# Adding beta to the input rows by an accumulating transfer, with eight input tiles, in programs without loops

## The chip, the cores and the metric

The kernel runs on one core of one Trainium2 chip. The metric is the time of one execution on the device in microseconds (us); lower is better. The engines of the core work through programs of their own and meet at semaphores: PE (TensorE) multiplies matrices and transposes, DVE (VectorE) does elementwise work and statistics, ACT (ScalarE) activations, POOL (GpSimd) small operations and the DMAs with an index, SP (SyncE) issues the plain DMAs.

## The reference

x has 50,000 rows of 128 float32 numbers, and there are 12,500 edges (src, dst) with 128 attributes each, sorted by dst. Two layers:

```python
h = relu(layernorm(x))
u = segment_sum(h[src], dst) + segment_sum(edge_attr, dst)
out = relu(u @ W1 + b1) @ W2 + b2 + h
x = x + layernorm(out) * gamma + beta          # layer 0

h = relu(layernorm(x))                          # layer 1
msg = silu(concat(h[src], edge_attr) @ mw1 + mb1)
agg = segment_sum(msg, dst)
x = x + h + silu(concat(h, agg) @ uw1 + ub1) @ uw2 + ub2
```

What is computed with beta is one sum per element of x: x + beta, and later + normalised row * gamma.

## The kernel before, in words

**Tiling.** A group is 7 x 128 = 896 rows, held as a tile of 128 partitions by 7 rows by 128 numbers (3584 bytes a partition, 448 KB). There are 84 groups: 14 of kind SRC (rows of x gathered by src), 14 of kind DST (gathered by dst), and 56 DENSE groups that cover x in order. They are worked in the order: first edge stage, SRC and DENSE in turn (groups 0 to 27); 4 DENSE; second edge stage, DST and DENSE in turn (32 to 59); DENSE for the rest (60 to 83). After group 83 come the updates of the rows that edges point to; messages are made in between, from tick 64 on.

**Ticks.** The five programs are written in ticks. In tick s an engine does something for group s, something else for group s-1, s-2, s-4 and so on, always in the same order. SP and POOL fetch the rows of group s+3 in tick s. DVE in tick s computes statistics of group s (L1218), its part of three rsqrt chains for the ticks before (`chain`, L1173), adds the aggregate or a constant row to group s-2 (L1229 to L1234), adds beta to the input rows of group s-1 (L1238), multiplies group s-4 by gamma (L1241), takes statistics of group s-2, sums up group s-4 as x1 = work + x_beta (L1260), and takes the statistics of that; then come a copy for the dense part (L1290), the sum y (L1283) and, for DST groups, eight comparisons (L388). ACT normalises: group s (L928), s-2 (L955), s-4 (L1007), seven instructions each, with hidden tiles and silu between.

**POOL.** Its program is one queue. In every second tick of the edge stages it gathers the rows of group s+3: index copy, a tiny operation that takes the waits (L409), and seven indirect DMAs of 128 rows (L842). In the ticks between it writes (L865) or reads (L881) the slot map with seven more. In the second edge stage it also adds two tiles (L851); in the message stage (ticks 65 to 78) it gathers message rows, seven DMAs a tick (L900); at the end it scatters the updated rows to out (L553). Before its first gather it waits for the constants to be loaded (L825).

**Rings.** The input tiles X are a ring of four, x_beta XB is another. So the fetch of group s+3 waits in tick s for h_done and x_beta of group s-1, that is, for ACT's and DVE's last read of the tile. `ready` is the semaphore that DVE sets at the end of its setup (L706); ACT and PE begin behind it.

**Loops.** Stretches of steady ticks run as hardware loops over a body of four ticks (`plan` L50, `run` L150): ticks 12 to 23, 40 to 55, 68 to 75, and 8 ticks of the updates. Counts of waits there come from registers.

## Time and profile before

| | us |
|---|---|
| median of 3 runs (lowest, highest) | 1236.09 (1235.67, 1238.7) |
| the profiled execution | 1235.22 |
| its span | 1233.4 |
| DVE busy | 1052.3 (85%) |
| PE busy | 904.6 (73%) |
| ACT busy | 877.6 (71%) |
| POOL busy | 768.3 (62%) |
| DMA queues, share of 16 engines | 38.8% plain, 6.4% issued by POOL |

The share of an engine is an average over stages with different limits. POOL's busy time leaves out the 0.30 us between two of its DMAs, which is named "issue" in the rows. The stages in the span: setup until 23 us; first edge stage until about 326 us; four dense ticks; second edge stage until about 728 us; dense ticks; messages from 802 us; the last group leaves DVE at about 1045 us; then updates, with the scatter to out from 1091 us.

### The profile page before, as it was taken

Reading aid. Unit: us, or ns where it says so; the run is one execution under the profiler, and the core shown is the slowest. Engines: PE = TensorE matmul, PEld = TensorE weight load, DVE = VectorE, ACT = ScalarE, POOL = GpSimd, SP = SyncE. Lnnn points to the kernel's source line nnn. Section 1 sums busy time; section 2 is a strip of 40 time slices with the busy share of each in tenths; the row PEclk is TensorE's granted clock in tenths of the full one; section 3 lists DMA queues with packets and bytes.
Section 4 is the critical chain, followed back from the end, with each engine's and each line's share of the span. In section 5 each row is a group of like instructions: output and inputs, shape, how many; then the busy total and the mean of one; then the engine's idle time right before and its main releaser. Section 6 shows DMA issues by size and latency. Waiting matters only on the chain. (4 is left out here: it accounts for less than half of the span.)

```text
span 1233.4 us, 18083 instructions
## 1 busy us (share of the span) xinstructions
PE 904.6 (73%) x4673; PEld 623.6 (51%) x4673; DVE 1052.3 (85%) x2831; ACT 877.6 (71%) x1976; POOL 768.3 (62%) x809
## 2 busy tenths in 40 slices
PE   1315654667658998899888985478988877999990
PEld 1213343344435665666656662236656644677770
DVE  4599899999998889999999999999999999444430
ACT  0468778888878778887888887889999977321210
POOL 5878888888437756888788751187777100047775
PEclk9956677676768999999999996679999989999995
DMA  4465465454443223443334322455666313467730
GB/s 138 65 120 129 110 165 147 134 175 140 124 165 112 86 78 121 145 165 107 111 113 144 133 82 105 142 174 178 202 197 226 129 60 114 162 231 233 244 125 31
DMA packets 72489, 171.52 MB, mean 139 GB/s; under 512 B 19635, under 2 KB 26315, under 8 KB 72418
## 3 DMA queue, kind: packets, MB, share of 16 engines
q1 hardware_dynamic: 53602, 151.21, 38.8%
q0 software_dynamic: 18816, 19.51, 6.4%
q8 instruction: 27, 0.44, 0.1%
q14 instruction: 44, 0.36, 0.1%
HBM read 105.95 MB, written 71.03 MB: 143 GB/s over the span
## 5 line engine op out<-in xcount | busy, mean ns | idle before, releaser
L928 ACT ACTIVATE work<-x_in,minus_mean_rstd,rstd 128x128 f32<-128x128 f32 x588 | 235.1, 481 | 114.7 <-DVE minus_mean_rstd L1204 114.6
L842 POOL DMA_INDIRECT x_in<-in_x,gather_index x196 | 234.4, 1196 | 60.2 <-issue 59.0
L1007 ACT ACTIVATE h<-x,minus_mean_rstd,rstd 128x128 f32<-128x128 f32 x588 | 234.6, 483 | 0.0
L955 ACT ACTIVATE work<-work,minus_mean_rstd,rstd 128x128 f32<-128x128 f32 x588 | 234.3, 481 | 0.0
L1127 PE MATMUL ps<-h1T,UW 128*128 128x512 f32 x224 | 124.8, 690 | 79.9 <-DVE h1T L1290 79.9
L275 DVE BATCH_NORM_STATS2 stats<-x_in 128x6 f32<-128x256 f32 x336 | 141.3, 424 | 22.4 <-DMA x_in<-in_x,gather_index 22.1
L1095 PE MATMUL ps<-ident,h 128*128 128x128 f32 x392 | 64.7, 315 | 109.9 <-ACT h L1007 109.6
L881 POOL DMA_INDIRECT map_value<-slot_of_node_scratch,map_index x98 | 123.7, 1262 | 28.8 <-issue 28.8
L275 DVE BATCH_NORM_STATS2 stats<-work 128x6 f32<-128x256 f32 x336 | 140.5, 419 | 0.0
L865 POOL DMA_INDIRECT slot_of_node_scratch<-map_value,map_index x98 | 122.2, 1247 | 27.8 <-issue 27.3
L1044 PE MATMUL ps<-uT,W 128*128 128x512 f32 x224 | 99.9, 569 | 36.6 <-ACT hidden L941 28.0
L275 DVE BATCH_NORM_STATS2 stats<-x 128x6 f32<-128x256 f32 x336 | 119.4, 418 | 2.9
L1082 PE MATMUL ps<-h,ident 128*128 128x512 f32 x224 | 116.6, 650 | 0.0
L1127 PEld LDWEIGHTS ps<-h1T,UW 128*128 128x128 f32 x224 | 47.4, 229 | 133.0 <-DVE h1T L1290 92.9
L553 POOL DMA_INDIRECT out<-msg_h,gather_index x98 | 96.8, 988 | 28.0 <-issue 26.5
L1086 PEld LDWEIGHTS ps<-UW,silu 128*128 128x128 f32 x784 | 104.5, 205 | 18.6 <-issue 6.7
L1095 PEld LDWEIGHTS ps<-ident,h 128*128 128x128 f32 x392 | 52.6, 163 | 114.0 <-ACT h L1007 91.7
L1086 PE MATMUL ps<-UW,silu 128*128 128x128 f32 x784 | 103.1, 286 | 0.0
L1057 PE MATMUL ps<-W,hidden 128*128 128x128 f32 x784 | 93.5, 277 | 0.0
L1057 PEld LDWEIGHTS ps<-W,hidden 128*128 128x128 f32 x784 | 89.7, 192 | 5.2 <-issue 5.2
L990 ACT ACTIVATE silu<-ps,UB 128x896 f32<-128x896 f32 x56 | 56.2, 1004 | 48.6 <-PE ps L1127 40.2
L1238 DVE TENSOR_TENSOR x_beta<-x_in,beta_row 128x896 f32<-128x896 f32 x84 | 90.8, 1081 | 0.0
(110 smaller groups left out, 1848.5 us busy)
## 6 DMA issues: line engine op xcount, KB each, us to landing
x_in<-in_x SPq DMA_DIRECT2D x56, 448.0 KB, 4.1
out<-y SPq DMA_DIRECT2D x56, 448.0 KB
key_row<-in_keys SPq DMA_DIRECT2D x28, 448.0 KB, 5.8
e_in<-in_e SPq DMA_DIRECT2D x14, 448.0 KB, 4.8
v_scratch<-v SPq DMA_DIRECT2D x14, 448.0 KB, 5.5
edge_part_scratch<-hidden SPq DMA_DIRECT2D x14, 448.0 KB, 6.3
h_src_scratch<-h SPq DMA_DIRECT2D x14, 448.0 KB
v_window<-v_scratch SPq DMA_DIRECT2D x14, 448.0 KB, 5.0
```

Of the source, the lines that this page charges most:

```text
L275: return dve.bn_stats(st[:, which, 2 * j:2 * j + 2, :].rearrange("p t k -> p (t k)"), paired(rows, j))
L842: pool.indirect_dma_start(out=X[(s + 3) % 4][:, u, :], out_offset=None, in_=x, in_offset=bass.IndirectOffsetOnAxis(ap=IX[n % 2][:, u:u + 1 ...
L865: pool.indirect_dma_start(out=slot_d, out_offset=bass.IndirectOffsetOnAxis(ap=MX[n % 2][:, u:u + 1], axis=0), in_=MV[n % 2][:, u:u + 1], i ...
L881: pool.indirect_dma_start(out=MV[n % 2][:, u:u + 1], out_offset=None, in_=slot_d, in_offset=bass.IndirectOffsetOnAxis(ap=MX[n % 2][:, u:u ...
L928: ins = act.activation(W[s % 4][:, u, :], X[s % 4][:, u, :], ACT.Relu, bias=nb[:, 0, u:u + 1], scale=rs[:, 0, u:u + 1])
L955: ins = act.activation(W[(s - 2) % 4][:, u, :], W[(s - 2) % 4][:, u, :], ACT.Identity, bias=nb[:, 1, u:u + 1], scale=rs[:, 1, u:u + 1])
L1007: ins = act.activation(H1[q % 2][:, u, :], Z[q % 4][:, u, :], ACT.Relu, bias=nb[:, 2, u:u + 1], scale=rs[:, 2, u:u + 1])
L1057: ins = pe.matmul(PS[3][:, u * P:(u + 1) * P], HD[:, c, u * P:(u + 1) * P], W2[:, c, :], start=False, stop=(c == HC - 1), skip_group_check ...
L1082: pe.matmul(PS[2][:, lo:hi], ID[:], flat(H1[(s - 6) % 2])[:, lo:hi], start=False, stop=False, skip_group_check=True)
L1086: ins = pe.matmul(PS[2][:, u * P:(u + 1) * P], S1[n % 2][:, u, :], U2[:], start=False, stop=True, skip_group_check=True)
L1095: ins = pe.transpose(PS[0][:, u * P:(u + 1) * P], H1[(s - 5) % 2][:, u, :], ID[:])
L1127: ins = pe.matmul(PS[0][:, lo:hi], UW[:, 0, :], flat(HT[number(s - 5) % 2])[:, lo:hi], start=True, stop=True)
```

## The change

- XB goes. The input ring X has eight tiles.
- DVE no longer adds beta (L1238 goes). Its setup copies beta seven times over into a tile B7 just ahead of the instruction that sets `ready`. L1260 adds the input tile itself, and waits for that tile's DMA.
- POOL issues in each tick s one DMA from B7 to the input tile of group s-1 with an add as its operation, SBUF to SBUF, 448 KB, once h_done says that ACT has read the tile. It stands behind the gathers of the tick and ahead of the rest. POOL's first gather waits for `ready`, not for the constants.
- Fetches of group s+3 wait for z_done of group s-5, since the tile is the one that L1260 of that group reads last.
- The first loads of the update stage wait for all of z_done.
- `plan` gives no loops: all ticks are written out.

```diff
@@ plan
-    lag, ahead = 8, 3
     loops = []
...
-            loops.append((lo, lo + (hi - lo) // BODY * BODY))
...
-    loops.append((lo, lo + (upd + n_edge_groups - lo) // BODY * BODY))
@@ tiles and semaphores
-        X = tiles("x_in", 4)
-        XB = tiles("x_beta", 4)
+        X = tiles("x_in", 8)
+        B7 = sb("beta_rows", [P, G, D])
-        x_beta = sem("x_beta_done")
+        x_beta = sems("x_beta_added", 4)
@@ update_sync
-                sp.wait_ge(h_done, NQ)
-                sp.wait_ge(x_beta, NQ)
+                sp.wait_ge(z_done, NQ)
@@ setup_vector
             then(dve.tensor_scalar(tmp3, LEAD[:], -float(FAR), float(FAR), ALU.mult, ALU.add))
+            dve.tensor_copy(B7[:], each(BT))
             dve.tensor_tensor(LIX[:], tmp3, KCF[:, 0:NT], ALU.add).then_inc(ready, 1)
@@ sync
-                    if s >= 1:
-                        sp.wait_ge(h_done, t.at(lambda q: q + 1, 1))
-                        sp.wait_ge(x_beta, t.at(lambda q: q + 1, 1))
+                    if s >= 5:
+                        sp.wait_ge(z_done, t.at(lambda q: q + 1, 5))
@@ gpsimd
-            pool.wait_ge(consts_in, 16 * len(CONSTS))
+            pool.wait_ge(ready, 1)
...
-                    if s >= 1:
-                        pool.wait_ge(h_done, t.at(lambda q: q + 1, 1))
-                        pool.wait_ge(x_beta, t.at(lambda q: q + 1, 1))
+                    if s >= 5:
+                        pool.wait_ge(z_done, t.at(lambda q: q + 1, 5))
...
+                if exists(s - 1):
+                    pool.wait_ge(h_done, t.at(lambda q: q + 1, 1))
+                    pool.dma_start(X[(s - 1) % 8][:], B7[:], accum_op=ALU.add).then_inc(x_beta[(s - 1) % 4], 16)
@@ vector
-                if exists(s - 1):
-                    dve.tensor_tensor(XB[(s - 1) % 4][:], X[(s - 1) % 4][:], each(BT), ALU.add).then_inc(x_beta, 1)
...
-                        dve.wait_ge(x_beta, t.at(lambda q: q + 1, 4))
+                        dve.wait_ge(x_beta[s % 4], t.at(lambda q: 16 * (q // 4 + 1), 4))
...
-                        dve.tensor_tensor(Z[s % 4][:], W[s % 4][:], XB[s % 4][:], ALU.add).then_inc(z_done, 1)
+                        dve.tensor_tensor(Z[s % 4][:], W[s % 4][:], X[(s - 4) % 8][:], ALU.add).then_inc(z_done, 1)
```

POOL's program in the first edge stage, at tick 5 and the start of tick 6, before (x_in is X, numbers are those of the buffers, the waits of an instruction stand in brackets):

```order
L835 COPY gather_index_0<-src_index 128x7 [waits x_gathered_0]
L409 TENSOR_TENSOR sink<-ones 1x1 [waits index_done,x_beta_done,h_done]
L842 DMA x_in_0<-in_x,gather_index_0 128x128 x7
L860 COPY map_index_1<-leader_index 128x7 [waits slots_set_1]
L861 COPY map_value_1<-edge_row_in_scratch 128x7
```

and the same place now:

```order
L822 COPY gather_index_0<-src_index 128x7 [waits x_gathered_0]
L397 TENSOR_TENSOR sink<-ones 1x1 [waits index_done,z_done]
L828 DMA x_in_0<-in_x,gather_index_0 128x128 x7
L834 DMA x_in_4<-beta_rows 128x896 [waits h_done]
L834 DMA x_in_5<-beta_rows 128x896 [waits h_done]
L849 COPY map_index_1<-leader_index 128x7 [waits slots_set_1]
```

The gathers wait for an older event, and two DMAs of beta, one of each tick of the pair, stand between them and the slot map.

DVE's program at the end of its setup, now (`beta_rows` is B7, L694 sets `ready`):

```order
L692 TENSOR_SCALAR work_2<-leader 128x98
L693 COPY beta_rows<-beta_row 128x896
L694 TENSOR_TENSOR leader_index<-work_2,key_col 128x98
L263 BN_STATS stats_0<-x_in_0 128x6 x4
L1180 TENSOR_SCALAR chain<-stats_0 128x21
```

The copy in the second row is new; what waits for `ready` waits for it too, and that is POOL's first instruction as well now:

```order
L809 MEMSET ones 128x128
L822 COPY gather_index<-src_index 128x7 [waits ready,tables_in]
L397 ISA
L397 TENSOR_TENSOR sink<-ones 1x1 [waits index_done]
L828 DMA x_in<-in_x,gather_index 128x128 x7
```

Before, the index copy in its second row waited for consts_in and tables_in.

## Rows read from the trace of the kernel before

**Rows 1.** Busy time of each engine (and instructions) by stage; last: PE clock, DMA share, GB/s.
```profile
core 0: us, PE busy (x) PEld busy (x) DVE busy (x) ACT busy (x) POOL busy (x), PEclk, DMA share, GB/s
162.15:304.62 142.47, 85.50 (x338) 56.26 (x338) 141.13 (x385) 122.67 (x293) 115.82 (x124) 0.70 0.51 146
304.62:371.93 67.31, 40.72 (x161) 26.70 (x161) 66.59 (x186) 55.09 (x133) 26.91 (x29) 0.71 0.47 146
371.93:473.35 101.42, 95.11 (x501) 64.00 (x501) 87.47 (x244) 81.59 (x176) 63.60 (x69) 0.97 0.30 98
473.35:728.29 254.94, 229.83 (x1328) 162.58 (x1328) 249.97 (x662) 215.00 (x478) 195.79 (x191) 1.00 0.38 126
728.29:803.52 75.23, 39.12 (x162) 24.67 (x161) 74.03 (x204) 61.49 (x154) 17.62 (x15) 0.69 0.34 116
803.52:953.76 150.24, 129.28 (x667) 87.67 (x667) 148.59 (x391) 137.06 (x311) 117.49 (x118) 0.94 0.60 196
953.76:1022.60 68.84, 55.21 (x272) 36.10 (x272) 67.16 (x177) 59.32 (x138) 6.30 (x5) 0.93 0.27 95
```

**Rows 2.** DVE in order of time, one tick (start us, length us).
```profile
253.47 1.09 DVE L1238 TENSOR_TENSOR x_beta<-x_in,beta_row 128x896 f32<-128x896 f32 x1
254.47 1.09 DVE L1241 TENSOR_TENSOR work<-work,gamma_row 128x896 f32<-128x896 f32 x1
```

**Rows 3.** POOL in order of time, first edge stage; in brackets the idle time before.
```profile
253.50 2.96 POOL L842 DMA_INDIRECT x_in<-in_x,gather_index  x1 [0.30 <-issue]
...
266.13 1.80 POOL L865 DMA_INDIRECT slot_of_node_scratch<-map_value,map_index  x1 [0.30 <-issue]
```

**Rows 4.** Waits of the whole span: us in total, times, longest.
```profile
POOL gather_index L548 <- DMA out<-y: 129.5, 1, 129.5
...
POOL sink L409 <- ACT work L928: 57.8, 14, 22.4
...
DVE stats L275 <- DMA x_in<-in_x,gather_index: 22.1, 7, 10.8
```

**Rows 5.** POOL, then DVE, at the last gather group of the first edge stage.
```profile
292.89 0.18 POOL L409 TENSOR_TENSOR sink<-ones 1x1 f32<-1x1 f32 x1
...
302.03 1.11 POOL L842 DMA_INDIRECT x_in<-in_x,gather_index  x1 [0.30 <-issue]
...
305.14 0.43 DVE L275 BATCH_NORM_STATS2 stats<-x_in 128x6 f32<-128x256 f32 x1
```

**Rows 6.** POOL, then DVE, at the start.
```profile
12.65 1.22 POOL L842 DMA_INDIRECT x_in<-in_x,gather_index  x1 [0.38 <-issue]
...
22.51 0.26 DVE L706 TENSOR_TENSOR leader_index<-work,key_col 128x98 int32<-128x98 f32 x1
23.37 1.42 DVE L275 BATCH_NORM_STATS2 stats<-x_in 128x6 f32<-128x256 f32 x4 [0.60 <-DMA x_in<-in_x,gather_index]
```

**Rows 7.** PE in one pair of ticks of the second edge stage.
```profile
612.60 1.77 PE L1044 MATMUL ps<-uT,W 128*128 128x512 f32 x4 [0.44 <-ACT uT L948]
...
619.15 1.77 PE L1044 MATMUL ps<-uT,W 128*128 128x512 f32 x4 [1.18 <-ACT hidden L941]
```

**Rows 8.** POOL, then PE, in the message stage.
```profile
859.05 1.04 POOL L900 DMA_INDIRECT v_window<-h_dst_scratch,gather_index  x1 [0.48 <-issue]
...
868.12 1.00 POOL L900 DMA_INDIRECT v_window<-h_dst_scratch,gather_index  x1 [0.30 <-issue]
...
870.67 1.04 POOL L900 DMA_INDIRECT msg_h<-h_dst_scratch,gather_index  x1 [0.48 <-issue]
...
870.77 0.93 PE L1115 MATMUL ps<-ident,v_window 128*128 128x128 f32 x7
```

**Rows 9.** DMA totals, then one issue: count, size of each, median us to landing.
```profile
DMA packets 72489, 171.52 MB, mean 139 GB/s; under 512 B 19635, under 2 KB 26315, under 8 KB 72418
...
x_in<-in_x SPq DMA_DIRECT2D x56, 448.0 KB, 4.1
```

**Rows 10.** DVE around the start of the update stage.
```profile
1043.48 1.09 DVE L1260 TENSOR_TENSOR x<-work,x_beta 128x896 f32<-128x896 f32 x1
...
1055.98 2.06 DVE L388 TENSOR_SCALAR equal<-key_row,key_col_group 128x128 f32<-128x128 int32 x8
```

More of the change, by code:

```diff
@@ L56, in plan @@
     kinds = first + gap + second + rest
-    lag, ahead = 8, 3
     loops = []
-    start = 0
-    for part in (first, gap, second, rest):
-        lo, hi = start + lag + (BODY if start == 0 else 0), start + len(part) - ahead
-        if part is rest:
-            lo, hi = max(lo, start + 4 + 4), min(hi, start + 4 + n_edge_groups)
-        if hi - lo >= 2 * BODY:
-            lo += (start - lo) % BODY
-            loops.append((lo, lo + (hi - lo) // BODY * BODY))
-        start += len(part)
     upd = len(kinds) + 3
-    lo = upd + 6
-    loops.append((lo, lo + (upd + n_edge_groups - lo) // BODY * BODY))
     return kinds, loops, len(first), len(first + gap + second) + 4, upd
@@ L736, in step @@
                 if is_kind(s + 3, DENSE):
-                    if s >= 1:
-                        sp.wait_ge(h_done, t.at(lambda q: q + 1, 1))
-                        sp.wait_ge(x_beta, t.at(lambda q: q + 1, 1))
-                    sp.dma_start(X[(s + 3) % 4][:], group_rows(x, t.at(dense_row, -3))).then_inc(x_loaded[(s + 3) % 4], 16)
+                    if s >= 5:
+                        sp.wait_ge(z_done, t.at(lambda q: q + 1, 5))
+                    sp.dma_start(X[(s + 3) % 8][:], group_rows(x, t.at(dense_row, -3))).then_inc(x_loaded[(s + 3) % 4], 16)
                 if is_kind(s + 3, SRC):
@@ L842, in step @@
                         pool.indirect_dma_start(
-                            out=X[(s + 3) % 4][:, u, :], out_offset=None, in_=x,
+                            out=X[(s + 3) % 8][:, u, :], out_offset=None, in_=x,
                             in_offset=bass.IndirectOffsetOnAxis(ap=IX[n % 2][:, u:u + 1], axis=0),
                             bounds_check=last_node, oob_is_err=False).then_inc(x_gathered[n % 2], 16)
+                if exists(s - 1):
+                    pool.wait_ge(h_done, t.at(lambda q: q + 1, 1))
+                    pool.dma_start(X[(s - 1) % 8][:], B7[:], accum_op=ALU.add).then_inc(x_beta[(s - 1) % 4], 16)
                 if is_kind(s - 5, DST):
@@ L927, in step @@
                     for u in range(G):
-                        ins = act.activation(W[s % 4][:, u, :], X[s % 4][:, u, :], ACT.Relu,
+                        ins = act.activation(W[s % 4][:, u, :], X[s % 8][:, u, :], ACT.Relu,
                                              bias=nb[:, 0, u:u + 1], scale=rs[:, 0, u:u + 1])
@@ L1217, in step @@
                     if exists(s):
-                        stats = pair_stats(dve, ST[s % 2], 0, X[s % 4], j)
+                        stats = pair_stats(dve, ST[s % 2], 0, X[s % 8], j)
                     chain(t, 3 + j)
```

## The prediction

> **What bounds the kernel now.** I read the stage table first, then the waits, then the order of time of single engines. A tick is the work on one group of 896 rows; its first DVE instruction is L1191. The stage table [rows 1] is cut where ticks 14, 26, 32, 39, 59, 66, 79 and 85 begin: DVE is busy for 141.13 of 142.47 us in ticks 14 to 25 and for 249.97 of 254.94 us in the second edge stage. By that table alone DVE is the bound nearly everywhere up to 1022 us, and the 84 additions of beta at L1238 are its spare fat: L1241 starts 1.00 us after L1238 [rows 2], so each occupies one microsecond of DVE, 84 us in all.
>
> The other engines say that this isn't the whole story. In ticks 1 to 12 DVE waits 22.1 us, in 7 waits, for the gathered rows of x [rows 4], so something behind the gathers is the bound there. That is POOL. A pair of ticks in the first edge stage costs it 14 indirect DMAs (7 gathers of x, 7 writes of the slot map), each 1.00 us plus 0.30 us until the next when undisturbed (the row at 868.12 us in [rows 8]): 18.2 us, about 1.4 us of small operations, and about 2.4 us of stretched DMAs, 22.0 us in all, which is also what DVE needs for the pair. The whole idle of POOL for a released ring tile is 57.8 us in 14 waits, the longest 22.4 us [rows 4], and these lie behind 340 us. In the first edge stage there is none: gather groups begin where map groups end. The last gather group of the stage begins with its sink at 292.89 us, its last DMA ends at 303.14 us, and DVE reads that tile at 305.14 us [rows 5]. The first group began at 12.65 us and was read at 23.37 us [rows 6]. From 12.65 to 303.14 us POOL works without a real pause and DVE is never more than some two microseconds behind a gather. POOL and DVE are both full there; relieving only DVE gains nothing.
>
> In the second edge stage, PE sets the pace beside DVE. Over ten pairs of ticks it is busy 229.83 of 254.94 us [rows 1], 23.0 us of 25.5 us a pair. Its pauses in a pair are four: for uT (0.44 us) and three for hidden tiles, of which the longest is 1.18 us [rows 7]. The three are round trips to an ACT that is itself in the middle of its rows of h; only the 0.44 us hangs on DVE.
>
> In the message stage (ticks 66 to 78) the POOL again runs through: gather groups start at 859.05 and 870.67 us, 11.6 us apart, and PE transposes a message tile at 870.77 us, 1.65 us behind the last DMA (868.12 + 1.00) that fills it [rows 8].
>
> Behind tick 84 nothing touches beta. The final scatter waits for the last store of y (129.5 us of POOL's idle [rows 4]) and then costs its own time.
>
> **The change part by part.**
>
> *Start.* POOL now waits for ready, not for the constants. DVE sets ready with L706, which ends at 22.77 us [rows 6], and the copy of beta into seven rows is put ahead of it. The trace has no such copy: below it can't be under 0.2 us (L706 with 98 elements takes 0.26), above it is the 1.08 us of any 128x896 instruction; I take 1.0. So ready is at 23.8 us. Between POOL's release and its first gather lies about 1 us (the index copy and the sink). The first gather starts at 24.8 instead of 12.65 us: **+12.1 us**. Nothing hides it, because POOL is full from there to 303 us. POOL used the wait of DVE for its first two gather groups; this head start is gone.
>
> *Accumulating DMAs on POOL.* One in each tick, 84 in all, each on POOL's queue between a gather group and the next map group. The trace has no direct DMA issued by POOL. Low end: the smallest POOL operation, 0.18 us [rows 5], plus 0.16 us of issue, 0.34 us. High end: the longest indirect DMA shown, 2.96 us, plus 0.30 us [rows 3]. The nearest row is the undisturbed indirect DMA, which also writes 128 rows: 1.00 + 0.30 = 1.3 us; I take it. Ahead of the last gather group of the first edge stage stand 22 of them: **+28.6 us** (7 to 72).
>
> *What POOL gets back.* Indirect DMAs that meet the burst of DVE instructions L1234, L1238, L1241 take 1.8 to 2.96 us, not 1.00: the one at 253.50 us starts as L1238 does (253.47) and ends 0.9 us behind the end of L1241 [rows 2, 3]. Without L1238 the burst is a microsecond shorter in each tick. The stretch isn't proportional: at 266.13 us the DMA pays 0.8 us for L1241 alone. I take 0.6 us a tick (bounds 0 and 1.08), over 24 ticks **-14.4 us**.
> The Trainium skill, "SBUF — State Buffer", section "SBUF: two separate sides", says that the port pair shared by DVE and GpSimd is an exclusive lock, held for the whole instruction, which a DVE operation with two SBUF inputs can hold. The durations in [rows 2, 3] agree in kind. Taken strictly, the full 1.08 us of each removed instruction would come back; what that makes of the time is rival B.
>
> So the tile of tick 26 is ready +12.1 + 28.6 - 14.4 = **+26.3 us** later.
>
> *Ticks 26 to 31.* No gather is pending, POOL has only its DMAs of beta, DVE is full (66.59 of 67.31 us): one microsecond a tick, **-6 us**.
>
> *Ticks 32 to 38.* PE is busy 95.11 of 101.42 us at granted clock 0.97 [rows 1], DVE waits for it (L1283): **0**.
>
> *Second edge stage, ticks 39 to 58.* PE can close only the 0.44 us a pair: 10 pairs, **-4 us**. DVE's other microseconds turn into waits for PE. POOL (busy or issuing for all but a microsecond of a pair) needs about 24.5 + 2.6 - 1.2 us, 26 us a pair, but its gathers now run well ahead of their use, so this is covered; if the cover went, it would cost under 1 us a pair.
>
> *Ticks 59 to 65* are dense, PE has half its time free [rows 1]: **-7 us**.
>
> *Message stage.* POOL adds 1.3 us and gets 0.6 us back per tick, and loses some 0.2 us of pauses: 14 x 0.7 - 2 = **+7.5 us** on the chain of message gathers. The same chain starts when the last h1 rows are stored (tick 63), so of the 7 us just counted 2 us are lost again: **+9.5 us** together.
>
> *Ticks 79 to 83.* DVE alone again, with ACT at 59.32 of 68.84 us: **-4 us**.
>
> *Ring of eight.* Gathers and loads now wait for z_done of tick s-5, a tick and more earlier than h_done of s-1. Nothing in the first edge stage waited for it, so it gives nothing there. The tile must have its beta before L1260. In the first edge stage that DMA is issued right behind the gather group, about 6 us ahead of the addition. A 448 KB load lands in 4.1 us [rows 9], so a wait of a few microseconds there is likely; DVE has more than 3 us to spare in each pair, so it costs nothing.
>
> *No loops.* Ten of the twelve ticks from 162.15 to 304.62 us run in a loop of four ticks, and DVE pauses for 1.3 us there in all [rows 1], so branches and register work cost it nothing now. The written-out program costs and gains **0**.
>
> *SP.* The first window of the update stage now waits for z_done of tick 87 in place of h_done, which ends with L1260 at 1044.57 us; DVE reads the window at 1055.98 us, 11 us later [rows 10], and loads land within 4 to 6 us: **0**.
>
> Sum: 26.3 - 6 - 4 - 7 + 9.5 - 4 = +14.8 us. The profiled execution took 1235.22 us (span 1233.4 us and 1.8 us around it), so 1250.0 us; the median of the runs is 0.9 us above it: **1251 us**.
>
> **The rivals.**
>
> *B. The port comes back in full.* POOL gets 1.08 us in each tick: 24 and 14 ticks at 0.48 us more, -18 us: 1233 us, no change. For it: the stretched DMAs end with the burst; against it: several pay for one member only.
>
> *C. POOL keeps up, DVE was the bound.* If the accumulating DMA cost POOL only its low end and the DMAs were not stretched, POOL would fall under DVE's pace. Then only the start remains of the additions: +12, -30 for ticks 2 to 31, -4, -7, -5 in the message stage (ACT is busy 137.06 of 150.24 us there), -4: -38 us, 1198 us. Against it: POOL's gapless rows at a full 22 us a pair.
>
> *D. The accumulation itself is the bound.* It reads two streams and writes one. Its landing time isn't in the trace; one pass is 4.1 us [rows 9], three are 12.3 us. With 84 in one queue that also carries the gathers, a tick can't be shorter than that. 83 ticks at 12.3 us from 36 us are 1057 us, against 1012 us for tick 84 now: about +45 us, 1281 us; it decides from 11.5 us a piece on. For it: the 16 engines are already busy for 0.5 to 0.6 of the first edge and message stages [rows 1]; against it: 84 x 459 KB are 38.5 MB beside 171.52 MB now [rows 9], which isn't much if one pass is all that counts.
> The Trainium skill, "DMA: Bandwidth & Descriptors", section "Anatomy of one DMA", fits a GpSimd-issued DMA as 2.0 us plus its bytes at 436 GB/s. An estimate by that page is 3.1 us for one pass of 459 KB, and by it D would not come about; no row here shows such a DMA.
>
> **How the numbers follow.** A, the forecast, 0.55, its own range 1238 to 1266 us (relief 0 to 1.08, DMA 1.0 to 1.6 us on POOL). B 0.17, C 0.10, D 0.18. A change of 0.3% is 3.7 us, about what a measurement of this kernel tells from none. Faster (under 1232.4): C, under half of B, little of A: 0.20. Within 0.3%: half of B and the low end of A: 0.15. Slower: 0.65. The range for 8 in 10 cuts C and the far part of D: 1224 to 1285 us.
>
> **What would show it.** The first gather at 24 to 25 us; DMAs x_in<-beta_rows of about 1.0 us on POOL, POOL without pause in the first edge stage and pairs of ticks of 23 to 24 us there, with DVE waiting for gathers; pairs still near 25.3 us in the second edge stage, with DVE's waits for PE; messages 12.0 us apart; the stretched indirect DMAs at most 2 us long. It is wrong if the DMA of beta costs POOL over 1.6 us or under 0.8 us, if DVE's waits in the first stage are for beta, or if PE's pauses in the second edge stage shrink by more than 0.5 us a pair.

## The result, and the profile after

The changed kernel took 1225.13 us (median of four runs, 1223.65 to 1226.76), the kernel before 1235.88 us in runs beside it: a ratio of 0.9909 with a 95% interval of 0.9887 to 0.9931. It is 0.9% faster; the forecast was 1251 us, 1.2% slower. The profiled execution took 1226.35 us with a span of 1224.4 us, 8.9 us less than the one that the forecast was summed against.

The stage table of the changed kernel. Its rows begin with ticks 14, 26, 32, 39, 59, 66 and 79. Those of [rows 1] do too, except the first: 162.15 us is the start of tick 13 there and not, as I wrote, of tick 14, so that row holds 13 ticks and the first row here 12.

```profile
core 0: us, PE busy (x) PEld busy (x) DVE busy (x) ACT busy (x) POOL busy (x), PEclk, DMA share, GB/s
179.41:320.45 141.04, 82.71 (x324) 52.88 (x324) 119.23 (x343) 113.81 (x271) 113.53 (x126) 0.69 0.70 183
320.45:385.10 64.65, 34.40 (x161) 24.48 (x161) 60.30 (x181) 55.00 (x133) 44.86 (x49) 0.78 0.77 204
385.10:485.52 100.42, 94.42 (x501) 64.16 (x501) 81.14 (x238) 81.00 (x176) 58.85 (x69) 0.97 0.48 127
485.52:735.45 249.93, 228.08 (x1329) 162.36 (x1328) 234.56 (x643) 216.11 (x479) 201.18 (x210) 1.00 0.59 164
735.45:805.37 69.92, 38.70 (x162) 24.25 (x161) 67.12 (x198) 61.39 (x154) 21.34 (x20) 0.70 0.65 183
805.37:945.73 140.36, 127.65 (x667) 87.09 (x667) 135.81 (x379) 135.05 (x310) 114.14 (x127) 0.96 0.83 243
945.73:1011.42 65.69, 56.20 (x272) 37.08 (x272) 61.56 (x172) 60.87 (x142) 17.18 (x20) 0.92 0.55 157
```

Ticks 14 to 25 took 132.00 us before, with DVE busy for 130.76 us:

```profile
172.62:304.62 132.00, 82.26 (x324) 53.41 (x324) 130.76 (x356) 113.77 (x272) 107.12 (x115) 0.71 0.51 146
```

Now they take 141.04 us, and DVE is busy for 119.23 us of them and waits. In the sixth row, the message stage, it is busy for 135.81 of 140.36 us, and the stage is 9.9 us shorter than before. The granted clock is within 0.02 of that before in each stage but the second (0.78, 0.71 before), so the differences are not PE's clock; in the second PE is busy for only 34.40 of 64.65 us.

The list of waits of the changed kernel (us in total, times, longest) says what DVE waits for:

```profile
POOL x_in L834 <- ACT work L917: 106.2, 17, 13.5
...
DVE stats L263 <- DMA x_in<-in_x,gather_index: 64.7, 14, 11.9
```

The wait for gathered rows went from 22.1 us in 7 waits [rows 4] to 64.7 us in 14, one for each SRC group. POOL is the bound there, as forecast. It waits 106.2 us for ACT's rows of h ahead of an accumulating transfer (L834), none of it in the first edge stage and 0.7 us in the second. No wait of DVE for beta is in the list. Two rows of the page give the transfers: 1.06 us each on POOL, and 4.4 us (median) from issue to landing.

```profile
L834 POOL DMA_DIRECT2D x_in<-beta_rows x84 | 83.9, 1058 | 106.4 <-ACT work L917 106.2
...
x_in<-beta_rows POOLq DMA_DIRECT2D x84, 448.0 KB, 4.4
```

Where the time went, by the start of ticks in both traces, in the forecast's own stages:

| stage | forecast, us | measured, us |
|---|---|---|
| to tick 27 (the gathers of the first edge stage are over) | +26.3 | +18.5 |
| tick 27 to 31 (forecast: 26 to 31) | -6 | -5.3 |
| ticks 32 to 38 | 0 | -1.0 |
| second edge stage, ticks 39 to 58 | -4 | -5.0 |
| ticks 59 to 65 | -7 | -5.3 |
| message stage, ticks 66 to 78 | +9.5 | -9.9 |
| ticks 79 to 83 | -4 | -4.8 |
| tick 84 to the end | 0 | +3.9 |
| sum | +14.8 | -8.9 |

Two rows carry the miss: 7.8 us in the first edge stage and 19.4 us in the messages. The experiments show that the small miss is the rest of two large ones.

### The profile page after: what moved, and what is told of

It reads as the page before. It is cut to its first block and busy times, and to the rows that moved or that the text cites. A ratio compares the mean times of both kernels' runs of the same rounds, so it can differ in the third digit from the quotient of the medians.

```text
span 1224.4 us, 16448 instructions
## 1 busy us (share of the span) xinstructions
PE 889.3 (73%) x4673; PEld 619.0 (51%) x4673; DVE 977.6 (80%) x2748; ACT 875.8 (72%) x1976; POOL 800.3 (65%) x893
## 5 line engine op out<-in xcount | busy, mean ns | idle before, releaser
L828 POOL DMA_INDIRECT x_in<-in_x,gather_index x196 | 214.7, 1095 | 65.4 <-issue 65.4
L263 DVE BATCH_NORM_STATS2 stats<-x_in 128x6 f32<-128x256 f32 x336 | 141.0, 423 | 64.7 <-DMA x_in<-in_x,gather_index 64.7
L1084 PE MATMUL ps<-ident,h 128*128 128x128 f32 x392 | 64.7, 315 | 139.7 <-ACT h L996 139.3
L1116 PE MATMUL ps<-h1T,UW 128*128 128x512 f32 x224 | 119.3, 663 | 54.6 <-DVE h1T L1277 54.6
L834 POOL DMA_DIRECT2D x_in<-beta_rows x84 | 83.9, 1058 | 106.4 <-ACT work L917 106.2
L854 POOL DMA_INDIRECT slot_of_node_scratch<-map_value,map_index x98 | 116.3, 1186 | 28.0 <-issue 28.0
L870 POOL DMA_INDIRECT map_value<-slot_of_node_scratch,map_index x98 | 112.3, 1146 | 32.2 <-issue 32.2
L1071 PE MATMUL ps<-h,ident 128*128 128x512 f32 x224 | 111.8, 627 | 0.0
L1075 PEld LDWEIGHTS ps<-UW,silu 128*128 128x128 f32 x784 | 102.1, 201 | 17.7 <-issue 4.8
L1270 DVE TENSOR_TENSOR y<-ps,x 128x896 f32<-128x896 f32 x56 | 60.8, 1086 | 44.7 <-PE ps L1075 44.7
```

Source lines behind the costliest of these rows:

```text
L263: return dve.bn_stats(st[:, which, 2 * j:2 * j + 2, :].rearrange("p t k -> p (t k)"), paired(rows, j))
L828: pool.indirect_dma_start(out=X[(s + 3) % 8][:, u, :], out_offset=None, in_=x, in_offset=bass.IndirectOffsetOnAxis(ap=IX[n % 2][:, u:u + 1 ...
L854: pool.indirect_dma_start(out=slot_d, out_offset=bass.IndirectOffsetOnAxis(ap=MX[n % 2][:, u:u + 1], axis=0), in_=MV[n % 2][:, u:u + 1], i ...
L870: pool.indirect_dma_start(out=MV[n % 2][:, u:u + 1], out_offset=None, in_=slot_d, in_offset=bass.IndirectOffsetOnAxis(ap=MX[n % 2][:, u:u ...
L1075: ins = pe.matmul(PS[2][:, u * P:(u + 1) * P], S1[n % 2][:, u, :], U2[:], start=False, stop=True, skip_group_check=True)
L1084: ins = pe.transpose(PS[0][:, u * P:(u + 1) * P], H1[(s - 5) % 2][:, u, :], ID[:])
```

## The experiments

Each kernel is the changed one or the one before with one edit; where "with the early start" is said, the edit of a1_start is in it too. Ratios are to the kernel before in runs beside it. "Tick 27" is the time at which DVE begins that tick in the profiled execution: 316.1 us before, 334.6 us in the changed kernel. How far may one read such times? The programs of a1_start and c1_actrow are the same up to the messages, and tick 27 begins at 320.8 us in one and at 324.3 us in the other; 3.0 of the 3.5 us arise before tick 10. The second edge stage, with the same program, took 249.9 us in a1_start and 246.4 us in m1_mix. So a difference of under some 4 us at tick 27 or in the second edge stage tells nothing, while a pair in ticks 14 to 25 (23.45 us in a1_start, 23.52 us in c1_actrow) and a message (10.76 us in the changed kernel, a1_start and m1_mix) repeat to within 0.1 us.

### The start (a1_start)

```
             pool.wait_ge(tables_in, 16 * len(TABLES))
-            pool.wait_ge(ready, 1)
+            pool.wait_ge(consts_in, 16 * len(CONSTS))
```

(The first map group, at tick 0, waits for ready as before, and it stands ahead of the first accumulating transfer.)

> The changed kernel, but POOL waits at its start for the constants again, and for ready only at the first map group (tick 0). Theory P (POOL is the bound of the whole first edge stage, so what it loses at the start is lost in full): the first gather starts at 12 to 13 us, tick 26 begins 11 to 13 us earlier, total 1213 us (1211 to 1216). Rival Q (DVE waits for the transfers' landing, which the 84 new DMAs slow down, not for POOL's issuing): the head start is eaten by the queue, ticks 1 to 26 come only 3 to 6 us earlier, 1220 us.

Measured: 1213.31 us, ratio 0.9817 (0.9800 to 0.9833). Tick 1 begins 12.4 us earlier, tick 27 13.8 us earlier, and up to tick 88 the distance stays at 13.7 us; behind it 1.2 us are lost again, and the spans differ by 12.5 us. What POOL loses at the start is lost in full. In the changed kernel the start reads:

```profile
24.00 0.19 POOL L822 COPY gather_index<-src_index 128x7 int32<-128x7 int32 x1 [21.55 <-DVE leader_index L694]
...
24.93 1.22 POOL L828 DMA_INDIRECT x_in<-in_x,gather_index  x1 [0.47 <-issue]
```

```profile
22.45 1.09 DVE L693 COPY beta_rows<-beta_row 128x896 f32<-128x896 f32 x1
23.46 0.25 DVE L694 TENSOR_TENSOR leader_index<-work,key_col 128x98 int32<-128x98 f32 x1
```

The copy of beta takes 1.09 us (forecast 1.0), and the first gather starts at 24.93 us (forecast 24.8), where it stood at 12.65 us before [rows 6].

### Without the accumulating transfers (a2_nodma, a5_nodma_start)

```
-                if exists(s - 1):
-                    pool.wait_ge(h_done, t.at(lambda q: q + 1, 1))
-                    pool.dma_start(X[(s - 1) % 8][:], B7[:], accum_op=ALU.add).then_inc(x_beta[(s - 1) % 4], 16)
...
-                        dve.wait_ge(x_beta[s % 4], t.at(lambda q: 16 * (q // 4 + 1), 4))
```

> The changed kernel without the accumulating transfers and without the wait for them: beta is not added at all; the late start, the ring of eight and the written-out program stay. Theory P with a net price of about 0.6 us of POOL for a DMA: 24 ticks of the first edge stage give 14 us, the message stage gives nothing (ACT sets 10.76 us a message there), 1211 us (1207 to 1214). With the price of 1.3 us of my forecast: -31 us down to DVE's own pace (20 us a pair), 1197 us. Rival Q: landing times of gathers fall back from 6.5 towards 4.1 us and DVE's waits go though POOL's rows keep their length; about 1200 us with POOL pausing.

> The changed kernel without the accumulating transfers (beta is not added at all) and with the early start of POOL. If POOL alone sets the first edge stage, the two repairs add up: 1203.4 - 12 to 13 = 1191 us (1189 to 1193), tick 27 begins at about 305 us. If DVE's own pace of 20 us a pair or the landing of gathers takes over: under 1189 us cannot be; over 1195 us would say that the start is worth less once the transfers are gone.

Measured: 1203.43 us, ratio 0.9736 (0.9720 to 0.9753), and with the early start 1191.73 us, ratio 0.9622 (0.9567 to 0.9677). Beta isn't added in these two. The two repairs add up (the early start is worth 11.7 us here and 11.8 us with the transfers), and DVE still waits for gathered rows in all 14 SRC groups of a2_nodma, 50.1 us, so POOL sets the first edge stage in both. The 84 transfers cost 22 us in all: 16.4 us up to tick 27 (0.7 us for each of the first 24; with the early start 14.5 us), 6.4 us in the second edge stage (2.8 us by the 246.4 us of m1_mix), and nothing in the messages, which run at 10.76 us each with and without them. My expectation left out the second edge stage and so came out 8 us too high.

The rows of POOL at the end of a gather group, first with the transfers (changed kernel), then without (a2_nodma), show the price of two that stand side by side:

```profile
204.46 1.00 POOL L828 DMA_INDIRECT x_in<-in_x,gather_index  x1 [0.30 <-issue]
205.46 1.91 POOL L834 DMA_DIRECT2D x_in<-beta_rows  x2
206.64 0.93 POOL L849 COPY map_index<-leader_index 128x7 int32<-128x7 int32 x1
...
207.78 0.23 POOL L397 TENSOR_TENSOR sink<-ones 1x1 f32<-1x1 f32 x1
```

```profile
216.48 1.00 POOL L828 DMA_INDIRECT x_in<-in_x,gather_index  x1 [0.30 <-issue]
217.48 0.19 POOL L846 COPY map_index<-leader_index 128x7 int32<-128x7 int32 x1
...
217.88 0.18 POOL L397 TENSOR_TENSOR sink<-ones 1x1 f32<-1x1 f32 x1
```

From the end of the last gather to the sink: 207.78 - 205.46 = 2.32 us against 217.88 - 217.48 = 0.40 us. That is 1.92 us for two, 0.96 us each, not 1.3 us: the second follows the first at once, and the copies overlap the second, so the 0.30 us between two indirect transfers has no counterpart here.

### The addition back on DVE (a4_addback)

```
+                if exists(s - 1):
+                    dve.tensor_tensor(XD[:], B7[:], each(BT), ALU.add)
```

(where L1238 stood before; XD is a spare tile that nobody reads; the transfers stay)

> The changed kernel with an addition of 128x896 on DVE (beta_rows + beta_row into a spare tile) where the removed one stood: DVE's time and its hold on the port are back, the transfers stay. If the relief of POOL was 0.6 us a tick as I forecast: +14 us in the first edge stage, +8 us in the messages, about +10 us in the stages bound by DVE, 1257 us. If it was nearly the whole microsecond (the message rows: stretches of 1.43 and 1.80 us became 1.05 and 1.14 us): +24, +14, +10, 1273 us. If the relief was nil and the DMA simply cheap: only +10 to +14 us, 1237 us.

Measured: 1272.08 us, ratio 1.0294 (1.0276 to 1.0311), close to the second of the three, but not by its parts. The additions cost 11.3 us up to tick 27 (0.47 us each; my relief was 0.6), 15.2 us in the second edge stage, where I had expected little, and 10.6 us in ticks 66 to 78.

The message stage decides what my forecast got wrong there. With addition and transfer a message takes 11.57 us (mean of ten, from tick 69 on), in the kernel before, with the addition alone, 11.53 us (11.76 us written out, b1_noloops, with one tick of 13.64 us in it); with the transfer alone 10.76 us, with neither 10.76 us. A transfer on POOL costs nothing there with or without the addition, and the addition costs 0.8 us. Ticks 80 and 81, in which POOL has hardly anything left to do, say the same: they keep the pace of the messages in both kernels. First the kernel before, then the changed one:

```profile
965.26:976.69 11.43, 10.11 (x56) 7.14 (x56) 11.33 (x32) 10.78 (x26) 0.00 (x0) 1.00 0.35 117
...
967.24:978.00 10.76, 9.34 (x49) 6.38 (x49) 10.42 (x31) 10.68 (x25) 0.83 (x1) 1.00 0.60 192
```

(Columns as in the stage table: PE, PEld, DVE, ACT, POOL.)

### Each transfer in two halves (a3_halves)

```
-                    pool.dma_start(X[(s - 1) % 8][:], B7[:], accum_op=ALU.add).then_inc(x_beta[(s - 1) % 4], 16)
+                    for lo, hi in ((0, 4), (4, G)):
+                        pool.dma_start(X[(s - 1) % 8][:, lo:hi, :], B7[:, lo:hi, :], accum_op=ALU.add).then_inc(...)
```

> The changed kernel with each accumulating transfer cut in two (4 and 3 of the 7 rows): twice the DMAs, the same bytes. Theory P (a price by the DMA, on POOL): +0.6 to +1.0 us in 24 ticks, POOL becomes the bound of the 14 messages at 11.4 to 11.7 us (+9 to +13), total 1248 us (1240 to 1262). Rival Q (a price by the bytes, in the queues): 1225 us, unchanged.

Measured: 1292.93 us, ratio 1.0468 (1.0447 to 1.0489). Tick 27 is 43.3 us later than in the changed kernel: 1.8 us for each of the 24 added transfers, with the same bytes. So the price goes by the transfer and not by the bytes, but it is two to three times what I had written down, and the total lies above my range. A message takes 11.69 us here, so in the messages too a second transfer is no longer free. The rows of POOL in the trace of a3_halves, at the end of a gather group:

```profile
201.11 1.00 POOL L828 DMA_INDIRECT x_in<-in_x,gather_index  x1 [0.31 <-issue]
202.10 3.67 POOL L835 DMA_DIRECT2D x_in<-beta_rows  x4
204.36 2.22 POOL L850 COPY map_index<-leader_index 128x7 int32<-128x7 int32 x1
204.55 3.04 POOL L851 COPY map_value<-edge_row_in_scratch 128x7 int32<-128x7 int32 x1
207.67 1.02 POOL L397 TENSOR_TENSOR sink<-ones 1x1 f32<-1x1 f32 x1
```

Four in a row move the sink's end to 208.69 us, 6.6 us behind the last gather; two moved it to 2.55 us, and without any it ends at 0.58 us. Why the third and fourth cost more than the first two was not settled.

### One word on the loops (b1_noloops, b2_poolloop, b3_otherloops)

The kernel before, with its table of loops empty (b1); with loops left on POOL alone (b2); with loops on all engines but POOL (b3, whose edit this is):

```
-            run(pool, step, -3, TICKS, loops)
+            run(pool, step, -3, TICKS, [])
```

> The kernel before with its programs written out without loops and nothing else changed. My step 'no loops' says 0: 1236 us (1234 to 1238). Rival (the loops' branches and register work cost POOL or DVE a little each tick): 1226 to 1232 us. Rival the other way: the ticks ahead of the loop (6 to 13) run at 23.4 to 24.6 us a pair and those in it (14 to 25) at 22.0; if the written-out form is what makes the first slower, the pairs of 14 to 25 become 23.4 us or more: +8 to +12 us, 1245 us.

> The kernel before, with loops on POOL alone; SP, PE, ACT and DVE are written out. If the 18 us that the written-out form costs (1255.8 against 1236 to 1239 us) come from POOL's own program (0.51 us instead of 0.15 us ahead of a group's first gather, waits as instructions of their own), this is as fast as the kernel before: 1237 us, pairs of 22.0 us in ticks 14 to 25. Rival (DVE's or another program's form shifts where the burst of DVE meets POOL's transfers): 1255 us.

> The kernel before, with loops on all engines but POOL, whose program is written out. If POOL's form is the cause: 1254 to 1256 us with pairs of 24 us in ticks 14 to 25; if it is another engine's: 1237 us.

Measured: b1 1255.78 us, ratio 1.0145 (1.0085 to 1.0204); b2 1237.56 us, ratio 1.0004 (0.9983 to 1.0026); b3 1249.46 us, ratio 1.0097 (1.0069 to 1.0125). Tick 27 begins 15.8, 2.1 and 11.6 us later than in the kernel before. The written-out form that I counted at nothing costs 1.4% of this kernel, 10 us more than even the slower rival of my expectation. The larger part sits in POOL's program: writing out that one alone costs 11.6 us at tick 27, writing out all others costs 2.1 us, which can't be told from nothing. b3 came out 5 us under what I had expected; whether the other programs have a share beside POOL's isn't settled, since the intervals of b1 and b3 overlap.

What differs in POOL's rows? First the kernel before, at a group outside its loops and at one inside:

```profile
137.70 0.18 POOL L409 TENSOR_TENSOR sink<-ones 1x1 f32<-1x1 f32 x1 [0.18 <-POOL gather_index L835]
138.40 1.07 POOL L842 DMA_INDIRECT x_in<-in_x,gather_index  x1 [0.51 <-issue]
...
203.86 0.18 POOL L409 TENSOR_TENSOR sink<-ones 1x1 f32<-1x1 f32 x1
204.19 1.08 POOL L842 DMA_INDIRECT x_in<-in_x,gather_index  x1 [0.15 <-issue]
```

Ahead of the first gather of a group POOL issues for 0.51 us in the first of these groups and for 0.15 us in the second. But this gap doesn't follow the form alone. In the changed kernel, written out as well, three of the first four groups have 0.15 us, and the loop of the second edge stage in the kernel before has 0.48 us:

```profile
78.00 1.93 POOL L828 DMA_INDIRECT x_in<-in_x,gather_index  x1 [0.15 <-issue]
```

```profile
612.60 1.04 POOL L842 DMA_INDIRECT x_in<-in_x,gather_index  x1 [0.48 <-issue]
```

The larger part of the difference is in the stretched transfers. In b1_noloops a pair of ticks from tick 18 on takes 24.2 us, and each of its two groups has two stretched transfers side by side:

```profile
197.80 2.85 POOL L853 DMA_INDIRECT slot_of_node_scratch<-map_value,map_index  x1 [0.30 <-issue]
200.95 1.79 POOL L853 DMA_INDIRECT slot_of_node_scratch<-map_value,map_index  x1 [0.30 <-issue]
...
209.19 2.01 POOL L830 DMA_INDIRECT x_in<-in_x,gather_index  x1 [0.31 <-issue]
211.50 1.79 POOL L830 DMA_INDIRECT x_in<-in_x,gather_index  x1 [0.30 <-issue]
```

Inside the loops of the kernel before, where a pair takes 22.0 us, there is one in each group (1.79 and 2.97 us). The same bursts of DVE, met at another point of POOL's order, cost 4.4 us a pair in the one case and 2.8 us in the other. In ticks 6 to 13 of the kernel before, which stand outside its loops, a pair takes 22.9 to 24.5 us; I had the numbers and did not ask why those ticks were slower.

### Beta on DVE again, in place (m1_mix)

```
+                if exists(s - 4) and s - 4 < 24:
+                    dve.wait_ge(h_done, t.at(lambda q: q + 1, 4))
+                    dve.tensor_tensor(X[(s - 4) % 8][:], X[(s - 4) % 8][:], each(BT), ALU.add).then_inc(x_own, 1)
```

(with the early start; the accumulating transfers serve tick 24 and later)

> The changed kernel with the early start, and beta of ticks 0 to 23 added on DVE in place in the ring tile (one instruction of 128x896 a tick), by the accumulating transfer from tick 24 on. Theory P (the DMAs cost POOL 16 us net in the first edge stage, DVE has 3.5 us to spare in a pair there): DVE and POOL both at 22.0 us a pair in ticks 14 to 25 as in the kernel before, tick 27 at about 316 us instead of 320.8: 1208 us (1205 to 1212). Rival (the burst of three on DVE stretches POOL's DMAs, 0.5 us a tick): equal to the early start alone, 1213 us.

Measured: 1218.73 us, ratio 0.9832 (0.9774 to 0.9890); tick 27 at 330.3 us, 9.5 us behind a1_start instead of 4.7 us ahead. I had taken the pair of 22.0 us of the kernel before as what additions on DVE allow; it was what they allow in a loop. The run is still the missing corner of a square. Tick 27 with the early start, and written-out programs throughout:

| | without the addition | with the addition |
|---|---|---|
| without the transfer | 306.3 us (a5) | 330.3 us (m1) |
| with the transfer | 320.8 us (a1) | 332.1 us (a4, 345.9 less the 13.8 of its late start, an estimate) |

Alone, the 24 additions cost 24.0 us, a full microsecond each, although DVE has time to spare; the transfers cost 14.5 us. Together they cost 25.8 us, not 38.5. The means of POOL's map writes show where the difference is: 1375 ns with additions alone, 1160 ns with both, 1157 ns in the changed kernel. By these means the two pieces compete for the same time of POOL.

The Trainium skill, "SBUF — State Buffer", section "SBUF: two separate sides", has the port pair of DVE and GpSimd locked for the whole of an instruction. Where no transfer of beta was in the way this case agrees in size (1.0 us of POOL for an instruction of 1.08 us); with the transfers it was 0.47 us, and there the measurement decides.

The ring of eight has no share that could be seen: b1_noloops, with the ring of four, has tick 27 at 331.9 us, m1_mix at 330.3 us, which is within what equal programs differ by.

### The transfers apart (m2_spread) and behind the sink (r0_order)

m2_spread, with the early start: in edge ticks the transfer is issued behind the map group.

```
-                if exists(s - 1):
+                if exists(s - 1) and not is_kind(s, SRC, DST):
                     pool.wait_ge(h_done, t.at(lambda q: q + 1, 1))
                     pool.dma_start(X[(s - 1) % 8][:], B7[:], accum_op=ALU.add).then_inc(x_beta[(s - 1) % 4], 16)
...
+                if exists(s - 1) and is_kind(s, SRC, DST):   # behind the map group
```

> The changed kernel with the early start, where every second accumulating transfer (of the edge ticks, first and second stage) is issued behind the map group and not ahead of it, so that no two stand side by side on POOL. Two side by side take 1.92 us from the end of the gather group to the next sink, one alone in the message stage about 0.6 to 0.7. If the price is by neighbourhood: 0.5 us a pair less in the first edge stage, some 6 us to tick 27, 2 to 4 us in the second: 1205 us (1203 to 1209). Rival (the price is by the DMA wherever it stands): 1213 us; and if the later transfers make DVE wait for beta, 1216 us or more with such a wait in the list.

Measured: 1217.14 us, ratio 0.9826 (0.9769 to 0.9882), tick 27 3.7 us behind a1_start. A pair still takes 23.5 us, so the price doesn't depend on the neighbour, and DVE now waits for beta, 12.9 us in two waits by name. One of them, in the trace of m2_spread:

```profile
76.40 1.09 DVE L1250 TENSOR_TENSOR x<-work,x_in 128x896 f32<-128x896 f32 x1 [7.60 <-DMA x_in<-beta_rows]
```

r0_order, with the early start, issues the two transfers of a pair behind the copies and the sink of the map group:

```
                     pool.wait_ge(map_index_done, t.at(lambda q: 2 * count(q, SRC)))
+                    if s >= 1:
+                        pool.wait_ge(h_done, t.at(lambda q: q + 1, 1))
                     take_waits(pool)
+                    add_beta(s)      # the transfers of ticks s - 2 and s - 1
```

> The changed kernel with the early start; in the two edge stages the two accumulating transfers of a pair are issued behind the small copies and the sink of the map group, instead of ahead of them. The rows show the copies 0.93 us long behind two transfers, 0.19 without. If the price of two transfers (1.92 us from the gather group's end to the sink) is that of the transfers themselves, the place changes nothing: 1213 us (1211 to 1215). Rival (the copies' waiting behind them is part of it): 0.5 to 0.7 us a pair less in both edge stages, 1201 to 1206 us.

Measured: 1212.47 us, ratio 0.9790 (0.9742 to 0.9838), as a1_start. The total came as expected. Tick 27 is 3.8 us later, and the second edge stage 4.6 us shorter (245.3 against 249.9 us). Both are about what equal programs differ by, so no effect of the place is shown.

### Loops on POOL in the changed kernel (r1_loops)

```
-            run(pool, step, -3, TICKS, loops)
+            run(pool, step, -3, TICKS, [(8, 24, 8), (40, 56, 8), (UPD0 + 6, UPD0 + 14, 4)])
```

(a third number is the ticks in a body; the order of r0_order and the early start are kept, all other engines stay written out)

> The same order, and POOL's program, alone of all, has loops again: ticks 8 to 23 and 40 to 55 in bodies of eight ticks (the ring of eight asks for that), the update stage in bodies of four. In the kernel before, loops on POOL alone were worth 12 to 18 us, 2.2 us a pair. If that is a property of POOL's program (0.36 us less ahead of the first gather, and fewer stretched transfers): 16 ticks of the first edge stage give 3 us (the gap alone) to 17 us, some more in the second: 1198 to 1208 us. Rival (it was only how the three-instruction burst of DVE met POOL's transfers, which the changed kernel hasn't): equal to the other order alone, within 3 us.

Measured: 1201.25 us, ratio 0.9700 (0.9648 to 0.9752): the fastest kernel here whose beta is added. Tick 27 is 12.0 us earlier than in r0_order; a pair in the loop takes 22.3 us instead of 23.6 us. The second edge stage, which has 16 ticks in a loop too, gains 0.2 us, although the gap ahead of its gather groups fell from 0.48 to 0.16 us there as well. First r0_order, then r1_loops, POOL's first gather of a group:

```profile
208.22 2.05 POOL L834 DMA_INDIRECT x_in<-in_x,gather_index  x1 [0.51 <-issue]
```

```profile
202.15 1.08 POOL L834 DMA_INDIRECT x_in<-in_x,gather_index  x1 [0.16 <-issue]
```

Of the 1.36 us a pair, 0.35 us are the gap ahead of the group and 0.9 us that its gathers are no longer stretched (mean 1.014 us against 1.146 us, seven of them). It is a property of POOL's program and not of the burst of three instructions alone, which this kernel doesn't have. That the gap is what moves the burst off the gathers is the likely reading, and only argued.

### A longer ACT in the messages (c1_actrow)

```
+                        halves = ((0, 64), (64, D)) if u < 3 and message(t, 2)[2] else ((0, D),)
+                        for lo, hi in halves:
+                            ins = act.activation(W[s % 4][:, u, lo:hi], X[s % 8][:, u, lo:hi], ACT.Relu, ...)
```

> The changed kernel with the early start; in the 14 ticks of the message stage three of ACT's seven rows of L917 are computed as two halves each (same work, three instructions more). A full row comes every 0.39 us; a half should take some 0.3 us, so ACT gets 0.6 to 0.7 us more a tick. If ACT sets the 10.76 us of a message: 11.4 us a message, +8 to +10 us, 1222 us. Rival (POOL, which is also without a pause there, or the message's gathers set it): 10.76 us as it was, 1213 us.

Measured: 1221.27 us, ratio 0.9862 (0.9836 to 0.9888); a message takes 11.42 us against 10.76 us. The number is the expected one, and with the halves ACT does set the pace: over nine messages it has no pause, and DVE waits for it in each.

```profile
849.80:952.60 102.80, 92.65 (x504) 64.58 (x504) 94.52 (x263) 102.80 (x245) 84.08 (x91) 1.00 0.85 242
...
DVE work L1230 <- ACT work L946: 7.3, 9, 0.9
```

(POOL's 84.08 us and the 18.2 us of issue between its DMAs fill this window nearly too; again its rows don't tell.) But ACT doesn't set the 10.76 us of the changed kernel. There it also runs without a gap, and comes round after 10.56 us of rows that touch:

```profile
877.10 2.83 ACT L917 ACTIVATE work<-x_in,minus_mean_rstd,rstd 128x128 f32<-128x128 f32 x7
879.79 2.83 ACT L944 ACTIVATE work<-work,minus_mean_rstd,rstd 128x128 f32<-128x128 f32 x7
882.48 0.92 ACT L969 COPY hidden<-ps 128x896 f32<-128x896 f32 x1
883.27 1.04 ACT L979 ACTIVATE silu<-ps,UB 128x896 f32<-128x896 f32 x1
884.17 2.83 ACT L996 ACTIVATE h<-x,minus_mean_rstd,rstd 128x128 f32<-128x128 f32 x7
886.86 0.94 ACT L1007 ACTIVATE v<-ps 128x896 f32<-128x896 f32 x1
887.66 0.53 ACT L917 ACTIVATE work<-x_in,minus_mean_rstd,rstd 128x128 f32<-128x128 f32 x1
```

In this way it catches up with DVE by 0.2 us a tick until tick 74, and from tick 75 on it pauses for 0.08 us in each. The halves came every 0.33 us, so six of them in place of three rows of 0.385 us add 0.83 us, and 10.56 + 0.83 = 11.39 us is, to 0.03 us, the message that was measured. What holds the 10.76 us is, by the rows, the round trip of PE and DVE. PE waits for DVE's h1T, then works without a pause until y is there, and DVE waits for that y:

```profile
892.08 1.77 PE L1116 MATMUL ps<-h1T,UW 128*128 128x512 f32 x4 [0.65 <-DVE h1T L1277]
...
898.93 1.73 PE L1075 MATMUL ps<-UW,silu 128*128 128x128 f32 x14
...
900.69 1.09 DVE L1270 TENSOR_TENSOR y<-ps,x 128x896 f32<-128x896 f32 x1 [0.21 <-PE ps L1075]
901.70 1.08 DVE L1277 COPY h1T<-ps 128x896 f32<-128x896 f32 x1
```

That is read and was not tested by a run of its own.

## Why the prediction was wrong

It said slower by 1.2% and the kernel is faster by 0.9%. The steps that failed are three: that POOL bounds the messages, that the transfers' cost and the additions' relief on POOL add up, and that the form of the programs is worth nothing. By its own steps:

- **Start, +12.1 us.** Right: +12.4 us at tick 1, and 13.8 us of the time at tick 27 by a1_start.
- **Accumulating DMAs on POOL, +28.6 us.** Mis-sized. The term took the indirect transfer's 1.00 + 0.30 us. Two side by side cost 0.96 us each, and what was left of that after fewer stretched transfers was 14.5 to 16.4 us up to tick 27.
- **What POOL gets back, -14.4 us.** With the transfers in place 11.3 us, near it. But I summed the two as if they were independent. The exchange of the 24 additions for the 24 transfers is 330.3 to 320.8 us, a gain of 9.5 us, where 28.6 - 14.4 made it a loss of 14.2 us. That is a miss of 24 us. (With POOL's loops on both sides, b2_poolloop against r1_loops, tick 27 moves from 318.2 to 312.6 us: the same sign.)
- **No loops, 0.** Wrong: +14 to +16 us up to tick 27 (m1_mix and b1_noloops against the kernel before) and 2.1 us, too little to be sure of, in the second edge stage. "DVE pauses for 1.3 us there in all" showed that loops cost DVE nothing; it said nothing on POOL, whose form decides. (The stretch it was read from holds 13 ticks, 11 of them in the loop.) This miss had the other sign and hid most of the one above: 13.8 - 9.5 + 14.2 = +18.5 us, which is the measured shift of tick 27. So it was luck that the signs set for this stage came true, pairs of 23 to 24 us (23.5) with DVE waiting for gathers: two terms were off by 24 and 14 us, in opposite directions.
- **Ticks 26 to 31, 32 to 38, 59 to 65, 79 to 83.** -6, 0, -7 and -4 us were -5.3, -1.0, -5.3 and -4.8 us.
- **Second edge stage, -4 us.** Right in its sum, -5.0 us, and not in its parts. Without additions and transfers the stage takes 243.6 us (a2 and a5) instead of 257.0 us (b1): 24.4 us a pair, and PE's waits for ACT fell from 27.2 to 18.6 us over the ten pairs, twice the 0.44 us a pair that I let it close. The transfers then cost 6.4 us: I had called POOL covered, but while it pauses for 17.7 us in this stage of a2_nodma, 0.9 us of pauses are left in the changed kernel. With 2.1 us for the written-out form that is -13.4 + 6.4 + 2.1 = -4.9 us, each term good to some 4 us only.
- **Message stage, +9.5 us.** The other step that failed, by 19.4 us: it was -9.9 us. I took POOL for the bound because its rows seemed to run through [rows 8]. Between the rows at 868.12 and 870.67 us, in the kernel before, stand two that I didn't weigh:

```profile
869.12 0.58 POOL L894 COPY gather_index<-slot_of_src 128x7 int32 x1
870.01 0.18 POOL L409 TENSOR_TENSOR sink<-ones 1x1 f32<-1x1 f32 x1 [0.31 <-DMA msg_h<-h_src_scratch]
```

  The copy has a mean of 0.26 us in a2_nodma, so it was lengthened here, and the sink waited; such waits for landings are 3.7 us in the stage. DVE was busy 148.59 of 150.24 us in that stage [rows 1] and was the bound, as a4_addback shows: the transfer on top of the addition changed nothing. With the addition gone the pace falls from 11.5 us to the 10.76 us of the round trip of PE and DVE, 0.2 us above ACT's own round (c1_actrow). In rival C I had written down that ACT is busy for 137.06 of 150.24 us, 10.5 us a tick, which left no more than a microsecond to win. The sum was wrong in itself, too: 14 x 0.7 - 2 is 7.8, not 7.5.
- **Ring of eight, 0.** Nothing that can be told from it. **SP, 0.** Nothing waits for it.
- **Tail, 0.** It was +3.9 us: ticks 84 and 86 are together 4.7 us longer. DVE waits there for PE's y (2.53 us in tick 84), and PE for ACT, which comes out of the message stage without slack. That is read from the rows and was not tested.

Of the rivals, D is out: a transfer lands after 4.4 us. An estimate by the Trainium skill, "DMA: Bandwidth & Descriptors", section "Anatomy of one DMA", had been 3.1 us; the trace has more, but nothing near the 11.5 us from which D decides (11.8 by its own sum, (1012 - 36) / 83). B, the port back in full, holds in size only without the transfers. C's time of 1198 us was not reached: POOL did not keep up, but a5_nodma_start (1191.73 us, without the adding of beta) and r1_loops (1201.25 us, with it) show that its saving was there to be had.

## What to carry to other kernels

When every row of an engine touches the next one, that doesn't make it the bound: its rows stretch and its small copies lengthen (0.58 us where the shortest is 0.20 us), so compare them with the shortest of their kind, and look for a stretch in which that engine has nothing to do and the pace stays. The same goes for an experiment that gives the expected number: c1_actrow made ACT the bound, and did not show that it had been. Two costs that fall on the same resource are not summed, but measured together. And a kernel that changes its loops changes the program of each engine: here the form of one engine's program was worth more than the operation that the change was about, so each such part is to be tried alone (the early start and loops on POOL, in the order of r0_order, made 0.9909 into 0.9700).

## What the runs showed of the hardware

- The form of POOL's program matters: in ticks 14 to 25 loops are worth 1.4 us (changed kernel, order of r0_order) to 1.9 us (kernel before) a pair. With it goes a gap ahead of a group of gathers, 0.51 us written out and 0.15 to 0.16 us in a loop there, but written-out groups at the start have 0.15 us and the loop of the kernel before in the second edge stage has 0.48 us. What sets this gap isn't shown.
- What a burst of DVE costs the indirect transfers of POOL depends on where it meets them: 2.8 or 4.4 us a pair for the same bursts.
- Accumulating transfers of 448 KB issued by POOL take 1.00 us of it alone and 0.96 us each when two stand side by side; four in a row (two of 256 KB, two of 192 KB) take 1.5 us each ((6.59 - 0.58) / 4).
